# Sliding-window attention and routed experts: mask, maximum and exponential divided anew between TensorE, VectorE and ScalarE, projection steps spread over more slots, and a fourth row buffer

## The chip, the cores and the metric

One NeuronCore of a Trainium2 chip runs the whole program in one launch. The metric is device time in microseconds (us). Engines are written as the profile writes them: PE is TensorE (PEld its weight loads), DVE is VectorE, ACT is ScalarE, POOL is GpSimd, SP issues DMAs.

## What is computed

The input is 8 sequences of 512 tokens, width 256. Three stages follow one another:

```
encoder:   6 layers, single head, relu feed-forward of width 1024
attention: h = h + Attn(layernorm(h)); 16 heads of 16, keys at most 32 away
           scores = q k^T / 4;  scores = where(|i - j| <= 32, scores, -inf)
           attn = softmax(scores);  out = (attn v) Wo + bo
experts:   h = h + FFN(layernorm(h)); gate -> sigmoid, best 2 of 4 groups, best 4 of 16 experts
           routed = sum of 4 experts of silu(x w1) * (x w3) w2, weighted; shared = 2 experts for all rows
```

Products that need accuracy run as three passes over a high and a low part of each operand (`passes`, lines 34 to 36).

## The kernel before

The encoder (to about 1796 us) is not touched. `attention` treats the 8 sequences w = 0..7 one behind the other, each as 8 **units** n: a tile i = n // 2 of 128 queries times a half c = n % 2 of the heads (8 heads). All engines walk the same list of **slots**, one unit apart; within an engine the order is the order of the code, and semaphores tie the engines together. Slot s does, for unit s: `score` on PE, the maximum on DVE; for the unit one back, `exp` on ACT; two back, `turn_probs` (8 transposes) on PE; three back, `pT_copy` on ACT and `mix` (probabilities times values) on PE; four back, `divide` on DVE. With r = slot - 8w, each sequence has further steps: statistics and normalization of x ahead of r = -4, turning x (r = -4), projections of queries and keys (`project`), of values (`values`), output projection and second layer norm (r = 6 to 14), the gate's logits (`turn_y`, `logits`, r = 11 to 17) and the gate's top-k on DVE in five parts (r = 18 to 22). So steps of up to three sequences meet in a slot, which are numbered here by r mod 8.

The scores of a unit are 128 x 1024 in PSUM (`ps_s`, one buffer). `score` (line 1645) first multiplies an identity with the band of 0 and -1e30, two matmuls of 512 columns (line 1658), then adds q k^T by 32 matmuls of 64x64 tiles (line 1666). DVE takes the negative maximum of each head (`neg_max`, 1388) and adds it into an SBUF tile (`subtract_max`, 1393), and one ACTIVATE of 1024 columns takes the exponential (1271). PE's next `score` waits for `less_max`, which `subtract_max` raises. x is normalized by ACT for all four tiles in the slot r = -5 (`x_norm`, line 1258). Queries and keys use two PSUM banks, shared with the values and the turned x.

`routed` (line 1797 on) has 80 steps q of two 128-row blocks sorted by expert, then 32 steps of the shared experts. SP loads rows into `xb` (three buffers of 256 KB), stores the result, and in q = 12 to 19 loads the residual (`load_sums`, 8 loads of 512 KB). Ahead of step 0, five late experts' weights (15 + 6 loads with the shared ones) come in; DVE splits them (line 2021) before the first product.

Of the kernel before, what the change touches and what calls it, by code (L numbers as in the profile page):

```python
# [20 lines left out]
P = 128  # L21
LAYERS, D, DF, V = 6, 256, 1024, 8000
BATCH, T = 8, 512
TT = T // P
# [913 lines left out]
class Signals:  # L938


    def __init__(self, nc, ctx):
        self.all = []

        def sem(name):
# [3 lines left out]
        self.x_in, self.z_stored, self.back_in = ([sem(f"{n}{i}") for i in range(3)]  # L948
                                                  for n in ("x_in", "z_stored", "back_in"))
# [17 lines left out]
def attention(nc, ins, both, route, outer, hidden, sorted_x, y_dram, h_dram):  # L967
# [4 lines left out]
    with ctx:  # L972
# [10 lines left out]

        band_r, ident_r = sb("band_r", [P, 3, P], F32R), sb("ident_r", [P, P], F32R)
# [31 lines left out]
        band = pT[1][:, 0:3, :]  # L1016
# [53 lines left out]
        band_ready = sem("band_ready")  # L1070
# [9 lines left out]
        qm_ready, scores, less_max, negmax_ready = sem("qm_ready"), sem("scores"), sem("less_max"), sem("negmax_ready")  # L1080
# [31 lines left out]
        def _(sp):  # L1112
# [16 lines left out]
            for dst, name in ((band, "band"), (hmask[:, :], "hmask"),  # L1129
                              (before4[:, :, :], "before4"), (before16[:, :, :], "before16"),  # L1130
                              (bq[:, :], "bq"), (bk[:, :], "bk")):
                sp.dma_start(dst, ins[name]).then_inc(consts_in, 16)
# [88 lines left out]
        def _(act_e):  # L1221
# [33 lines left out]
            def x_norm(w, i):  # L1255
                act_e.wait_ge(nb_ready, w)
# [39 lines left out]
            for slot in range(FIRST_SLOT, LAST_SLOT + 1):  # L1296
# [7 lines left out]
                for w, r in active(slot):  # L1304
                    if w > 0 and r == -5:
                        for i in range(TT):
                            x_norm(w, i)
# [3 lines left out]
                    if r == -3:  # L1311
                        query(w, 0)
                        key(w, 0)
                    if r == -2:
                        values(w, 0)
                        query(w, 1)
                    if r == -1:
                        key(w, 1)
                        values(w, 1)
                    if r in (1, 3):  # L1320
                        values(w, (r + 3) // 2)
                    if r in (11, 15):
                        yT_high(w, (r - 11) // 4)
                    if r in (13, 17):
                        gate_exp_of(w, (r - 13) // 4)
                if slot + 4 in range(EXPERTS):
# [3 lines left out]
        def _(dve):  # L1330
# [23 lines left out]
            def x_shift(w):  # L1354

                dve.wait_ge(rs_ready, 4 * w)
                dve.wait_ge(x_ready, 4 * w)
                dve.scalar_tensor_tensor(out=nb[:, :], in0=mv[:, :, 0], scalar=-1.0, in1=rs[:, :], op0=ALU.mult,
                                         op1=ALU.mult).then_inc(nb_ready, 1)
# [207 lines left out]
            for slot in range(FIRST_SLOT, LAST_SLOT + 1):  # L1567
# [8 lines left out]
                if unit(slot):  # L1576
                    neg_max(*unit(slot))
                    subtract_max(*unit(slot))
# [4 lines left out]
                for w, r in active(slot):  # L1583
                    if w > 0 and r == -5:
                        x_shift(w)
# [20 lines left out]
        def _(pe):  # L1606
# [12 lines left out]
            def project(w, c, which):  # L1619
# [4 lines left out]
                elif c == 1:  # L1624
                    pe.wait_ge(v_ready, 4 * w + 1)
# [8 lines left out]
            def values(w, n):  # L1634
                pe.wait_ge(*((q_ready, 2 * w + 1), (q_ready, 2 * w + 2), (k_ready, 2 * w + 2),
# [10 lines left out]
            def score(w, n):  # L1646
# [5 lines left out]
                wait(pe, less_max, 8 * w + n)  # L1652
                if w == 0 and n == 0:
                    pe.wait_ge(band_ready, 2)

                kind = 0 if i == 0 else 2 if i == TT - 1 else 1
                for r in range(2):
                    pe.matmul(ps_s[:, HALF_C * r:HALF_C * r + HALF_C, :], ident_r[:, :],
                              band_r[:, kind, :].unsqueeze(1).broadcast_to([P, HALF_C, P]), start=True, stop=False,
                              skip_group_check=True)  # L1660
                for h in range(HALF_C):
                    for b in range(2):
                        first_key = window(2 * i + b)
                        for r in range(2):
# [3 lines left out]
                                          kf[w % 2][rows, c, first_key:first_key + WIN], start=False, stop=True,  # L1668
                                          skip_group_check=True)
# [93 lines left out]
            for slot in range(FIRST_SLOT, LAST_SLOT + 1):  # L1763
# [15 lines left out]
                for w, r in active(slot):  # L1779
# [3 lines left out]
                    if r == -3:  # L1783
                        project(w, 0, 0)
                        project(w, 0, 1)
                    if r == -2:
                        values(w, 0)
                        project(w, 1, 0)
                    if r == -1:
                        project(w, 1, 1)  # L1790
                        values(w, 1)
                    if r in (1, 3):
                        values(w, (r + 3) // 2)
# [10 lines left out]
def routed(nc, ins, both, route, signals, sorted_x, sorted_z, y_dram, h_dram, out):  # L1804
# [4 lines left out]
    with ctx:  # L1809
# [8 lines left out]
        xb = [sb(f"xb{i}", [P, 2, D]) for i in range(3)]  # L1818
# [386 lines left out]
```

## Time and profile before

| what | us |
|---|---|
| median of three runs (2714.78 to 2725.0) | 2716.16 |
| the profiled execution's own time | 2717.54 |
| its span | 2715.5 |
| first scores to last scores (attention) | 1821.0 to 2269.5 |
| first rows load of the experts' stage | 2336.6 |
| PE busy, share of the span | 2482.1, 91% |
| DVE, ACT, POOL busy | 2047.0 (75%), 1312.7 (48%), 1445.3 (53%) |

The profile is of one execution, which took 1.4 us more than the median; 2.04 us of it lie around the span. Busy times are unions over a whole span; the stages have different limits, so each is read by itself.

### The profile page before, as it was taken

How to read it: one execution, taken by the hardware profiler on the slowest of the kernel's cores; microseconds unless marked ns; L12 is line 12 of the kernel's file. 1: busy time of each engine (PE TensorE's matmuls, PEld its weight loads, DVE VectorE, ACT ScalarE, POOL GpSimd, SP SyncE). 2: the span in 40 equal slices, each digit the busy share in tenths (PEclk: the TensorE clock that was granted, in tenths of full speed). 3: DMA queues.
4: the chain of work that ended last, by engine and by line, in shares of the span. 5: the costliest groups of instructions: out<-in, count | busy, mean ns of one | idle time of the engine just before them, and what ended most of it. 6: DMA issues, size and time to landing. Idle time of an engine off the chain costs nothing. (4 is left out here: it accounts for less than half of the span.)

```text
span 2715.5 us, 57930 instructions
## 1 busy us (share of the span) xinstructions
PE 2482.1 (91%) x20168; PEld 2260.3 (83%) x20168; DVE 2047.0 (75%) x5262; ACT 1312.7 (48%) x2229; POOL 1445.3 (53%) x1326
## 2 busy tenths in 40 slices
PE   4999999999999999999999999968999878389997
PEld 3899989998999899998999899857777766389887
DVE  5777787778777877778777877746677776556878
ACT  2555555555555555555555555436444333256542
POOL 6555565567655655566655655543212246272645
PEclk8999999999999999999999999979999997699999
DMA  5110011101110111002100002021011013496854
GB/s 129 69 38 34 18 53 47 46 20 53 47 45 17 22 59 46 31 20 69 46 31 13 23 16 78 12 67 54 33 41 40 25 65 111 165 315 202 253 171 159
DMA packets 130735, 189.19 MB, mean 70 GB/s; under 512 B 13680, under 2 KB 105200, under 8 KB 130544
## 3 DMA queue, kind: packets, MB, share of 16 engines
q1 hardware_dynamic: 116720, 148.87, 16.3%
q0 software_dynamic: 13824, 37.77, 4.6%
q8 instruction: 121, 1.98, 0.3%
q14 instruction: 70, 0.57, 0.1%
HBM read 85.92 MB, written 74.97 MB: 59 GB/s over the span
## 5 line engine op out<-in xcount | busy, mean ns | idle before, releaser
L318 POOL TENSOR_TENSOR hid_lo<-hid,hid_hi 128x512 fp32r<-128x512 f32 x384 | 512.5, 1348 | 50.6 <-ACT hid_hi L413 49.8
L408 ACT ACTIVATE hid<-ps_hid,b 128x512 f32<-128x512 f32 x384 | 264.7, 689 | 424.3 <-PE ps_hid L36 335.7
L34 PE MATMUL ps_hid<-w_hi,hid_lo 128*128 128x256 f32 x1536 | 449.0, 292 | 3.6 <-POOL hid_lo L318 3.6
L35 PE MATMUL ps_hid<-w_lo,hid_hi 128*128 128x256 f32 x1536 | 436.4, 284 | 0.0
L36 PE MATMUL ps_hid<-w_hi,hid_hi 128*128 128x256 f32 x1536 | 435.7, 284 | 0.0
L340 POOL TENSOR_TENSOR rs<-ve,minus_half 128x1 f32<-128x1 f32 x192 | 130.6, 680 | 512.4 <-DVE ve L611 511.9
L34 PE MATMUL ps_hid<-h1T_hi,w_lo 128*128 128x512 f32 x768 | 307.1, 400 | 10.4 <-ACT hid L408 8.4
L34 PEld LDWEIGHTS ps_hid<-w_hi,hid_lo 128*128 128x128 f32 x1536 | 295.8, 193 | 15.3 <-issue 11.2
L35 PE MATMUL ps_hid<-h1T_lo,w_hi 128*128 128x512 f32 x768 | 302.7, 394 | 0.0
L36 PE MATMUL ps_hid<-h1T_hi,w_hi 128*128 128x512 f32 x768 | 301.3, 392 | 0.0
L35 PEld LDWEIGHTS ps_hid<-w_lo,hid_hi 128*128 128x128 f32 x1536 | 296.0, 193 | 0.0
L36 PEld LDWEIGHTS ps_hid<-w_hi,hid_hi 128*128 128x128 f32 x1536 | 295.6, 192 | 0.0
L418 ACT ACTIVATE ps_s<-ps_s 128x512 f32<-128x512 f32 x192 | 113.2, 589 | 327.3 <-PE ps_s L757 327.3
L413 ACT ACTIVATE hid_hi<-hid 128x512 fp32r<-128x512 f32 x384 | 242.8, 632 | 15.1
L623 DVE SCALAR_TENSOR_TENSOR state<-x,rs,be 128x256 f32 (+1 forms) x192 | 159.9, 833 | 92.0 <-POOL rs L340 86.5
L34 PE MATMUL ps_m<-v_hi,exp_lo 128*128 128x258 f32 x768 | 220.0, 286 | 7.5 <-DVE exp_lo L541 7.3
L35 PE MATMUL ps_m<-v_lo,exp_hi 128*128 128x258 f32 x768 | 218.2, 284 | 0.0
L36 PE MATMUL ps_m<-v_hi,exp_hi 128*128 128x258 f32 x768 | 218.1, 284 | 0.0
L336 POOL TENSOR_TENSOR rs<-ve,minus_half 128x1 f32<-128x1 f32 x196 | 132.5, 676 | 137.2 <-DVE ve L557 132.5
L566 DVE SCALAR_TENSOR_TENSOR h<-x,rs,be 128x256 f32<-128x256 f32 x192 | 162.0, 844 | 52.6 <-POOL rs L336 49.2
L1930 POOL DMA_INDIRECT f_back<-sorted_z,r_row x128 | 121.6, 950 | 146.7 <-DMA sorted_z<-f_zb 82.4
L34 PEld LDWEIGHTS ps_hid<-h1T_hi,w_lo 128*128 128x128 f32 x768 | 144.6, 188 | 36.5 <-ACT hid L408 11.5
(292 smaller groups left out, 7068.8 us busy)
## 6 DMA issues: line engine op xcount, KB each, us to landing
hraw<-state SPq DMA_DIRECT2D x48, 512.0 KB, 3.0
sorted_x<-zeros SPq DMA_DIRECT2D x20, 1024.0 KB, 5.5
f_xb<-sorted_x SPq DMA_DIRECT2D x80, 256.0 KB, 4.2
sorted_z<-f_zb SPq DMA_DIRECT2D x80, 256.0 KB, 3.5
w_raw<-in_w SPq DMA_DIRECT2D x12, 1024.0 KB, 10.1
w_raw<-in_moe SPq DMA_DIRECT2D x48, 128.0 KB, 2.3
y_dram<-a_y SPq DMA_DIRECT2D x8, 512.0 KB
w_raw<-y_dram SPq DMA_DIRECT2D x8, 512.0 KB, 6.3
```

What stands on the lines that cost most here:

```text
L34: pe.matmul(out, a[1], b[0], start=first, stop=False)
L35: pe.matmul(out, a[0], b[1], start=False, stop=False)
L36: return pe.matmul(out, a[0], b[0], start=False, stop=last)
L318: pool.tensor_tensor(hid_lo[:, f, :], hid[f % 2][:, :], hid_hi[:, f, :].bitcast(F32), ALU.subtract).then_inc(hid_lo_ready, 1)
L336: pool.tensor_tensor(rs1[:, i:i + 1], ve1[:, i:i + 1], minus_half[:, :], ALU.pow).then_inc(rs1_ready, 1)
L340: pool.tensor_tensor(rs2[:, i:i + 1], ve2[:, i:i + 1], minus_half[:, :], ALU.pow).then_inc(rs2_ready, 1)
L408: act.activation(hid[f % 2][:, :], ps_hid[f % 2][:, :], ACT.Relu, bias=b1[:, f:f + 1]).then_inc(hid_ready, 1)
L413: act.activation(hid_hi[:, f, :], hid[f % 2][:, :], ACT.Copy).then_inc(hid_hi_ready, 1)
L418: act.activation(ps_s[c][:, :], ps_s[c][:, :], ACT.Exp).then_inc(exp_ready, 1)
L566: dve.scalar_tensor_tensor(out=h1[par][:, i, :], in0=x1[:, i % 2, :], scalar=rs1[:, i:i + 1], in1=be1[:, :], op0=ALU.mult, op1=ALU.add).th ...
L623: dve.scalar_tensor_tensor(out=state[:, bass.ds(at, 1), i, :].rearrange("p b d -> p (b d)"), in0=x2[:, i % 2, :], scalar=rs2[:, i:i + 1], ...
L1930: pool.indirect_dma_start(out=back[t % 3][:, j, :], out_offset=None, in_=sorted_z[t // TILES], in_offset=bass.IndirectOffsetOnAxis(ap=rout ...
```

## The change

Five edits. (1) `score` on PE loses the two band matmuls; the q k^T matmuls start their own sums. DVE adds the band while it copies the scores from PSUM to SBUF (`mask_scores`), and PE's next `score` waits for that alone (`masked`). DVE takes the negative maximum from the SBUF tile, and ACT does eight exponentials of 128 columns, each with that head's maximum as bias. (2) x is normalized one tile in each of the slots r = -8 to -5, at the end of ACT's slot, with the shift computed tile by tile. (3) The projections stand at r = -3 (q0), -2 (k0, then q1), -1 (k1), and the values at r = 0, 1, 2, 3, where before it was q0 k0; v0 q1; k1 v1 and v2, v3 at r = 1, 3. q1 goes into the bank of k0 and waits for k0's copy by ACT in the same slot. (4) The rows of `routed` have four buffers, laid over `both.y` and `both.x`; the first four loads go ahead of the late experts'. (5) The residual loads move from SP to ACT's queue, one in every fourth step from q = 10. Band and identity copies for the band matmul go too.

```
+        self.x_in = [sem(f"x_in{i}") for i in range(4)]
-        band_r, ident_r = sb("band_r", [P, 3, P], F32R), sb("ident_r", [P, P], F32R)
+        band = sb("band", [P, 3, P])
...
             def x_norm(w, i):
-                act_e.wait_ge(nb_ready, w)
+                act_e.wait_ge(nb_ready, 4 * w - 4 + i + 1)
...
             def exp(w, n):
-                act_e.wait_ge(less_max, 8 * w + n + 1)
+                act_e.wait_ge(negmax_ready, 8 * w + n + 1)
                 weights = s[(8 * w + n) % 3]
-                act_e.activation(weights[:, :, :], weights[:, :, :], ACT.Exp).then_inc(probs, 1)
+                for h in range(HC):
+                    m = act_e.activation(weights[:, h, :], weights[:, h, :], ACT.Exp, bias=negmax[:, n % 2, h:h + 1])
+                m.then_inc(probs, 1)
...
-                dve.tensor_copy(band_r[:, :, :], band).then_inc(band_ready, 1)
-                dve.tensor_copy(ident_r[:, :], ident[:, :]).then_inc(band_ready, 1)
...
+            def mask_scores(w, n):
+                i = n // 2
+                dve.wait_ge(scores, 8 * w + n + 1)
+                wait(dve, pT_ps, 8 * w + n - 2)
+                kind = 0 if i == 0 else 2 if i == TT - 1 else 1
+                dve.tensor_tensor(s[(8 * w + n) % 3][:, :, :], ps_s[:, :, :],
+                                  band[:, kind, :].unsqueeze(1).broadcast_to([P, HC, P]), ALU.add).then_inc(masked, 1)
+
             def neg_max(w, n):
-                dve.wait_ge(scores, 8 * w + n + 1)
-                wait(dve, less_max, 8 * w + n - 1)
-                dve.tensor_reduce(negmax[:, n % 2, :], ps_s[:, :, :], AX_X, ALU.max, negate=True).then_inc(negmax_ready, 1)
-
-            def subtract_max(w, n):
-                dve.wait_ge(negmax_ready, 8 * w + n + 1)
-                wait(dve, pT_ps, 8 * w + n - 2)
-                dve.tensor_tensor(s[(8 * w + n) % 3][:, :, :], ps_s[:, :, :], negmax[:, n % 2, :].unsqueeze(2).broadcast_to([P, HC, P]),
-                                  ALU.add).then_inc(less_max, 1)
+                dve.wait_ge(masked, 8 * w + n + 1)
+                wait(dve, probs, 8 * w + n - 1)
+                dve.tensor_reduce(negmax[:, n % 2, :], s[(8 * w + n) % 3][:, :, :], AX_X, ALU.max,
+                                  negate=True).then_inc(negmax_ready, 1)
...
             def score(w, n):
-                wait(pe, less_max, 8 * w + n)
-                for r in range(2):
-                    pe.matmul(ps_s[:, HALF_C * r:HALF_C * r + HALF_C, :], ident_r[:, :],
-                              band_r[:, kind, :].unsqueeze(1).broadcast_to([P, HALF_C, P]), start=True, stop=False,
-                              skip_group_check=True)
+                wait(pe, masked, 8 * w + n)
...
-                                          kf[w % 2][rows, c, first_key:first_key + WIN], start=False, stop=True,
-                                          skip_group_check=True)
+                                          kf[w % 2][rows, c, first_key:first_key + WIN], start=True, stop=True)
...
                     if r == -3:
                         project(w, 0, 0)
+                    if r == -2:
                         project(w, 0, 1)
-                    if r == -2:
-                        values(w, 0)
                         project(w, 1, 0)
                     if r == -1:
                         project(w, 1, 1)
-                        values(w, 1)
-                    if r in (1, 3):
-                        values(w, (r + 3) // 2)
+                    if r in range(TT):
+                        values(w, r)
...
-        xb = [sb(f"xb{i}", [P, 2, D]) for i in range(3)]
+        xb = [buf[:, i:i + 2, :] for buf in (both.y, both.x) for i in (0, 2)]
...
             def load_rows(n):
-                wait(sp, xT_ps, n - 2)
+                wait(sp, xT_ps, n - 3)
...
-            load_rows(0)
+            for n in range(4):
+                load_rows(n)
             for e in range(LATE, EXPERTS):
                 load_expert(sp, ins, SHARED + e, late_raw[:, e - LATE, :], late_in)
-            load_rows(1)
-            load_rows(2)
...
             for q in range(-1, STEPS + 2):
...
+                if q - 10 in range(0, 4 * BATCH, 4):
+                    load_sums((q - 10) // 4)
```

ACT's queue in the slots 2 to 4 (r mod 8) of one sequence, before: `a_vw` is the copy of values, `y_tok` the normalized x, `a_pT` the copy of turned probabilities, `a_s` the exponential, `r_w_lo` from `a_ps_c` the turned o and y, from `a_ps_a` the turned x.

```order
L1276 ACTIVATE a_pT<-a_ps_p 128x1024
L1271 ACTIVATE a_s<-a_s 128x1024
L1286 ACTIVATE r_w_lo<-a_ps_c 128x512
L1265 ACTIVATE a_vw<-a_ps_a 128x32x16
L1258 ACTIVATE y_tok<-a_x,a_nb,a_rs 128x256 x4
L1276 ACTIVATE a_pT<-a_ps_p 128x1024
L1271 ACTIVATE a_s<-a_s 128x1024
```

The same place of the changed kernel, from slot 2 on:

```order
L1262 ACTIVATE a_vw<-a_ps_a 128x32x16
L1255 ACTIVATE y_tok<-a_x,a_nb,a_rs 128x256
L1275 ACTIVATE a_pT<-a_ps_p 128x1024
L1269 ACTIVATE a_s<-a_s,a_negmax 128x128 x8
L1285 ACTIVATE r_w_lo<-a_ps_c 128x512
L1262 ACTIVATE a_vw<-a_ps_a 128x32x16
L1255 ACTIVATE y_tok<-a_x,a_nb,a_rs 128x256
L1275 ACTIVATE a_pT<-a_ps_p 128x1024
L1269 ACTIVATE a_s<-a_s,a_negmax 128x128 x8
```

The four normalizations that stood together ahead of one `a_pT` now stand one each behind the values' copies, and every exponential is eight instructions.

PE at the join of slot 7 and slot 0 of a sequence, before (mix, turned y, scores, transposes, turned o, mix, scores):

```order
L1699 MATMUL a_ps_x<-a_vw,a_pT 64x17 x16
L1610 MATMUL a_ps_c<-ident,a_y 128x128 x4
L1658 MATMUL a_ps_s<-a_band_r,a_ident_r 128x512 x2
L1666 MATMUL a_ps_s<-a_kf,a_qm 64x128 x16
L1676 MATMUL a_ps_p<-ident,a_s 128x128 x8
L1718 MATMUL a_ps_c<-ident,zeros 128x128 x2
L1699 MATMUL a_ps_x<-a_vw,a_pT 64x17 x16
```

And in the changed kernel (the first of four like triples of the values' matmuls shown):

```order
L1689 MATMUL a_ps_x<-a_vw,a_pT 64x17 x16
L1609 MATMUL a_ps_c<-ident,a_y 128x128 x4
L1657 MATMUL a_ps_s<-a_kf,a_qm 64x128 x16
L1666 MATMUL a_ps_p<-ident,a_s 128x128 x8
L1708 MATMUL a_ps_c<-ident,zeros 128x128 x2
L34 MATMUL a_ps_a<-a_wv_hi,r_w_lo 128x256
L35 MATMUL a_ps_a<-a_wv_lo,r_w_lo 128x256
L36 MATMUL a_ps_a<-a_wv_hi,r_w_lo 128x256
```

The two 512-column matmuls are gone from between the small ones, and slot 0 has the first values' 12 matmuls, which stood in slot 6.

## Rows read from the trace of the kernel before

**Rows 1.** Engines by stage: busy us (instructions), PEclk, DMA share, GB/s.
```profile
1821.07:2269.45 448.38, 393.84 (x5601) 335.94 (x5599) 325.64 (x854) 201.70 (x293) 144.41 (x163) 0.95 0.14 47
...
2360.00:2605.00 245.00, 227.75 (x1857) 216.99 (x1856) 172.10 (x373) 141.23 (x310) 120.81 (x126) 1.00 0.78 249
```

**Rows 2.** The same view, eight slots: PE, PEld, DVE, ACT, POOL.
```profile
2007.19:2064.89 57.70, 51.88 (x743) 44.60 (x742) 43.10 (x120) 25.54 (x38) 12.47 (x16) 0.97 0.08 29
```

**Rows 3.** Waits of PE in those eight slots: us in total, times, longest.
```profile
PE a_ps_p L1676 <- ACT a_pT L1276: 4.9, 4, 2.6
PE a_ps_c L1610 <- DVE x_tok L1414: 0.7, 1, 0.7
```

**Rows 4.** Timeline, PE: starts of slots 4, 5 and 6, and slot 4's transposes.
```profile
2007.19 0.71 PE L1658 MATMUL a_ps_s<-a_band_r,a_ident_r 128*128 128x512 f32 x2
...
2011.57 1.94 PE L1676 MATMUL a_ps_p<-ident,a_s 128*128 128x128 f32 x8 [2.63 <-ACT a_pT L1276]
...
2016.23 0.73 PE L1658 MATMUL a_ps_s<-a_band_r,a_ident_r 128*128 128x512 f32 x2
...
2025.01 0.71 PE L1658 MATMUL a_ps_s<-a_band_r,a_ident_r 128*128 128x512 f32 x2
```

**Rows 5.** Timeline, PE, slot 1: band, scores, output projection, transposes; slot 2.
```profile
2045.83 0.73 PE L1658 MATMUL a_ps_s<-a_band_r,a_ident_r 128*128 128x512 f32 x2
...
2046.49 1.10 PE L1666 MATMUL a_ps_s<-a_kf,a_qm 64*64 64x128 f32 x32
...
2047.53 0.39 PE L34 MATMUL a_ps_c<-a_wo_hi,r_w_lo 128*128 128x256 f32 x1
...
2048.46 1.04 PE L1676 MATMUL a_ps_p<-ident,a_s 128*128 128x128 f32 x8
...
2053.25 0.71 PE L1658 MATMUL a_ps_s<-a_band_r,a_ident_r 128*128 128x512 f32 x2
```

**Rows 6.** Timeline, ACT, end of slot 3 and slot 4.
```profile
2007.47 0.60 ACT L1286 ACTIVATE r_w_lo<-a_ps_c 128x512 fp32r<-128x512 f32 x1 [6.43 <-PE a_ps_c L1610]
2007.97 0.59 ACT L1265 ACTIVATE a_vw<-a_ps_a 128x512 f32<-128x512 f32 x1
2008.45 2.07 ACT L1258 ACTIVATE y_tok<-a_x,a_nb,a_rs 128x256 f32<-128x256 f32 x4
2010.41 1.01 ACT L1276 ACTIVATE a_pT<-a_ps_p 128x1024 f32<-128x1024 f32 x1
2011.32 1.05 ACT L1271 ACTIVATE a_s<-a_s 128x1024 f32<-128x1024 f32 x1
```

**Rows 7.** Groups by form, ACT: total and mean ns of one, by shape.
```profile
L408 ACT ACTIVATE hid<-ps_hid,b 128x512 f32<-128x512 f32 x384 | 264.7, 689 | 424.3 <-PE ps_hid L36 335.7 <-POOL hid_lo L318 87.3
...
L418 ACT ACTIVATE ps_s<-ps_s 128x512 f32<-128x512 f32 x192 | 113.2, 589 | 327.3 <-PE ps_s L757 327.3
...
L1281 ACT ACTIVATE r_w_lo<-a_ps_c 128x256 fp32r<-128x256 f32 x32 | 12.3, 385 | 26.2 <-PE a_ps_c L1718 26.2
```

**Rows 8.** Timeline, DVE, slot 4: low part of y, maximum, subtraction, low part of o.
```profile
2008.11 0.69 DVE L1435 TENSOR_TENSOR r_w_lo<-a_ps_c,r_w_lo 128x512 fp32r<-128x512 f32 x1 [0.48 <-ACT r_w_lo L1286]
...
2012.44 1.22 DVE L1388 TENSOR_REDUCE a_negmax<-a_ps_s 128x8 f32<-128x1024 f32 x1
2013.69 1.22 DVE L1393 TENSOR_TENSOR a_s<-a_ps_s,a_negmax 128x1024 f32<-128x1024 f32 x1
...
2016.66 0.42 DVE L1409 TENSOR_TENSOR r_w_lo<-a_ps_c,r_w_lo 128x256 fp32r<-128x256 f32 x1
```

**Rows 9.** Engines by stretch: mix and logits, then the scores behind them.
```profile
2079.50:2082.80 3.30, 3.30 (x49) 2.83 (x48) 1.16 (x11) 0.00 (x0) 1.56 (x2) 1.00 0.39 159
2082.90:2086.30 3.40, 3.40 (x38) 2.42 (x38) 0.44 (x1) 3.21 (x5) 0.33 (x1) 0.51 0.00 0
```

**Rows 10.** Waits of PE, 2360 to 2700 us, in the experts' stage.
```profile
PE f_ps_x L2067 <- DMA f_xb<-sorted_x: 8.2, 9, 1.7
```

**Rows 11.** Timeline, SP: issue of two row loads.
```profile
2345.02 0.94 SPq L1879 DMA_DIRECT2D f_xb<-sorted_x  x2
```

More of the change, by code:

```diff
@@ L946, in sem @@
             return self.all[-1]
-        self.x_in, self.z_stored, self.back_in = ([sem(f"{n}{i}") for i in range(3)]
-                                                  for n in ("x_in", "z_stored", "back_in"))
+        self.x_in = [sem(f"x_in{i}") for i in range(4)]
+        self.z_stored, self.back_in = ([sem(f"{n}{i}") for i in range(3)] for n in ("z_stored", "back_in"))
         self.to_go_in, self.gone, self.acc_in, self.out_done = sem("to_go_in"), sem("gone"), sem("acc_in"), sem("out_done")
@@ L1079, in attention @@
         v_ps, v_ready = sem("v_ps"), sem("v_ready")
-        qm_ready, scores, less_max, negmax_ready = sem("qm_ready"), sem("scores"), sem("less_max"), sem("negmax_ready")
+        qm_ready, scores, masked, negmax_ready = sem("qm_ready"), sem("scores"), sem("masked"), sem("negmax_ready")
         probs, pT_ps, pT_ready = sem("probs"), sem("pT_ps"), sem("pT_ready")
@@ L1127, in load_to_go @@
                 sp.dma_start(to_go[w % 2], y_dram[w, :, :, :]).then_inc(to_go_in[w % 2], 16)
-            for dst, name in ((band, "band"), (hmask[:, :], "hmask"),
+            for dst, name in ((band[:, :, :], "band"), (hmask[:, :], "hmask"),
                               (before4[:, :, :], "before4"), (before16[:, :, :], "before16"),
@@ L1304, in _ @@
                 for w, r in active(slot):
-                    if w > 0 and r == -5:
-                        for i in range(TT):
-                            x_norm(w, i)
                     if r == -4:
@@ L1325, in _ @@
                         gate_exp_of(w, (r - 13) // 4)
+                for w, r in active(slot):
+                    if w > 0 and r + 8 in range(TT):
+                        x_norm(w, r + 8)
                 if slot + 4 in range(EXPERTS):
@@ L1576, in _ @@
                 if unit(slot):
+                    mask_scores(*unit(slot))
                     neg_max(*unit(slot))
-                    subtract_max(*unit(slot))
                 if slot == -2:
@@ L1583, in _ @@
                 for w, r in active(slot):
-                    if w > 0 and r == -5:
-                        x_shift(w)
+                    if w > 0 and r + 8 in range(TT):
+                        x_shift(w, r + 8)
                     if r == -4:
@@ L1624, in project @@
                 elif c == 1:
-                    pe.wait_ge(v_ready, 4 * w + 1)
+                    pe.wait_ge(q_ready, 2 * w + 1)
                 if w == 0:
@@ L1784, in _ @@
                         project(w, 0, 0)
+                    if r == -2:
                         project(w, 0, 1)
-                    if r == -2:
-                        values(w, 0)
                         project(w, 1, 0)
@@ L1790, in _ @@
                         project(w, 1, 1)
-                        values(w, 1)
-                    if r in (1, 3):
-                        values(w, (r + 3) // 2)
+                    if r in range(TT):
+                        values(w, r)
                 if unit(slot - 3):
@@ L2066, in turn_rows @@
                     for i in range(2):
-                        m = pe.transpose(ps_x[n % 2][:, k, i * P:(i + 1) * P], xb[n % 3][:, i, k * P:(k + 1) * P],
+                        m = pe.transpose(ps_x[n % 2][:, k, i * P:(i + 1) * P], xb[n % 4][:, i, k * P:(k + 1) * P],
                                          ident[:, :])
```

35 lines of the change are left out of this document (14 added, 21 removed).

## The prediction

> **What bounds it now.** By stages first [rows 1]: only attention (448 us for 64 units, 7.0 us each) and the experts' steps (245 us) are touched. In attention PE is busy 88% of the time, DVE 73%, ACT 45%: PE bounds most slots, and DVE is close. Eight slots, from one slot 4 to the next, [rows 2] take 57.7 us. PE waits 5.6 us in them: 4.9 for ACT's copy of turned probabilities, of which 2.63 in slot 4 alone [rows 4], and 0.7 for DVE's residual ahead of turned y [rows 3]. The cause: ahead of that copy ACT does four normalizations, 1.96 us [rows 6]. After this idle time the same eight transposes take 1.94 us [rows 4] where they take 1.04 in slot 1 [rows 5], since the granted clock was at its lower level, 1.2 GHz of 2.4; I put that loss at 1.7 us with the matmuls behind them. So PE's own work is 57.7 - 5.6 - 1.7 = 50.4 us, 6.3 per slot. DVE works 43.1 us, 45.4 with the gaps between its small dependent operations.
>
> **The parts.**
>
> *Band off PE.* Line 1658 to line 1666 is 0.66 us [rows 5]. 64 x 0.66 = 42 us of PE work go; per sequence PE is left with 50.4 - 5.3 = 45.1 us.
>
> *DVE.* Two passes of 1024 columns before, 1.22 us each, two after; the one from PSUM keeps its shape, the one from SBUF may differ. Both kinds take 1.22 today [rows 8], so I take no difference (bounds, an estimate: a tenth either way, 64 x 0.12 = 8 us of DVE work, of which the DVE-bound quarter of the slots would show 2). PE is let go after the first of them, 1.25 us earlier, which matters only where PE waits for DVE.
>
> *Eight exponentials.* From 256 to 512 columns an ACTIVATE goes from 385 to 589 ns, so 128 columns are 283; the bias adds 100 (689 against 589) [rows 7]. Behind one another they start 0.11 us sooner than their length (0.59 long, 0.48 apart) [rows 6]: 8 x 0.383 - 7 x 0.1 = 2.4 us against 1.05. That is +1.3 us per unit, 84 us of ACT time. Bounds: 2.0, and 4.0 if each were spaced as the normalizations, 0.49. ACT goes from 25.5 to 36 us of the sequence, so it doesn't bound by its sum; the exponentials have a slot's slack.
>
> *Normalizations spread.* The burst of 1.96 us goes, 0.49 us stands in four slots.
>
> *What comes late next.* I walked one sequence. ACT: 0.5 us for each copy of 512 columns and each normalization, 1.0 for `a_pT` [rows 6]. PE: scores 1.05, output projection 0.93, and 4.8 from the transposes to the end of slot 1 [rows 5], which I split by matmul counts into 0.9, 1.45 for a step of values (a projection has the same columns, 1.4), 1.05 for the mix and 1.35 for logits. In the even slots PE does only the scores (1.05; 1.7 with the band) between the end of the slot before and its transposes; ACT must do what is left over and then `a_pT`.
> - Slot 0: turned y, key, `a_pT`: 2.2, wait 1.2.
> - Slot 2: gate, values, x, `a_pT`: 2.2, wait 1.1.
> - Slot 4: turned y, values, x, `a_pT`: 2.6, wait 1.5, and mix 0.4 for DVE's `divide`.
> - Slot 5: DVE's chain from the start of slot 4: low y (at +0.9, [rows 8]), gate part 3.3, divide, two passes from +5.2, low x, low o, which ends at 2017.08, +9.9 [rows 4, 8]. PE's output projection of slot 5 needs it. Before, slot 4's 9.04 us and band and scores (1.7) put PE there at +10.7, so this chain was covered; now PE is there at +7.6 and waits 2.3 us.
> - Slot 6: query, `a_pT`: 0.7; q1 shares its bank with k0 and waits for eight exponentials, o and the key copy: 0.9.
>
> Together 8.1 us: 45.1 + 8.1 = 53.2 us, against 57.7. DVE's chain takes part of what the stall gives back: slots 4 and 5 go from 17.8 us [rows 4] to 15.4.
>
> *The clock.* From 2079.5 to 2082.8 PE was busy all the time, at 2.4 GHz, with the end of a projection, a mix of 17 columns and logits of 16, and then the scores ran at 1.2 GHz (0.51) [rows 9]. So small matmuls don't hold the clock, idle or not. The change takes 1024 dense columns out of just these places (mix, logits, scores, wait, transposes) and has a wait of about 1 us in four of them. I price a fall at 1.5 us, between the 0.9 of slower transposes [rows 4, 5] and the 1.7 above, and expect 1.7 per sequence that aren't hidden behind DVE: 53.2 + 2.6 = 55.8.
> The Trainium skill ("TensorE: Matmul & The Clock Gate", Part 4, PE-mode transpose) says that transposes do not count as PE-busy the way other matmuls do; by that rule the clock would fall at each of the five joins named in the second rival, and the sum would be 2732 instead of 2693.5. The trace neither agrees nor disagrees: no row parts transposes from the waits around them.
>
> *Sum for attention.* The sequences with all steps take 57.7 us here and up to 0.8 more where the clock falls once more; at 58.1: 4 x -2.3 = -9 for sequences 2 to 5. Sequence 1 has no gate on DVE in its slots, so its stall comes back more fully, against values moved in from elsewhere: -3. Sequence 0: two values' steps leave the start-up, its normalization burst goes, ACT has expert weights to copy: -5. Sequence 6 holds the first set's placement on DVE, which stays as it is: -2. Sequence 7 and the drain, DVE-bound, pay the longer exponentials: +1. Sum -18.
>
> *Experts.* PE waits 8.2 us for rows behind 2360 us [rows 10]. A fourth buffer lets each load go one step (3.0 us) earlier, and the longest of these waits is 1.7; the residual loads leave SP's queue, where they stand ahead of a row load in eight steps. I take 7.5 off. The late experts' loads are now behind three more row loads, issued every 0.47 us [rows 11]: +1.5 us before the first product (bounds 0 and 3). ACT's eight DMA issues lie in its idle time (if not: under 0.5 us each, 4 us). Sum -6.
>
> Total -24: 2717.5 - 24 = 2693.5. The profiled execution is 1.4 us above the median, which is within the runs' spread; I keep 2693.5.
>
> **Rivals.**
> - *The clock stays up.* No unhidden falls in five sequences: 5 x 2.6 = 13 us more, 2680. For it: the mean clock over eight slots is 0.97 now [rows 2], with 2.3 us of waits for `a_pT` outside slot 4 [rows 3, 4]. Against: [rows 9].
> - *The clock falls at each join* (slower than before or equal). Places: slots 7/0, 1/2, 3/4, 4/5, 5/6. Five falls at 1.5 us are 7.5 us per sequence instead of 2.6: 8 x 4.9 = 39 us, 2732. For it: [rows 9]. Against: the mean clock of 0.97 [rows 2], though two of the eight slots have nothing but scores, transposes and a mix today. The gain is gone from two further unhidden falls per sequence on.
> - *ACT becomes the bound.* If the eight instructions took 4.0 us, `a_pT` would come 0.6 us later in slots 1 and 3 and 1.6 in slot 6: 2.8 x 8 = 22 us back, 2715, no change. Against: the two spacings [rows 6].
> - *The walk is right but the small waits vanish*, since early slots give DVE and ACT time: up to 15 us more, 2678.
> - *The experts' stage gains nothing*, DMA share 0.78 [rows 1] being the limit there: 2701.
>
> **Numbers.** 0.5%, about what a measurement of this kernel can tell from no change, is 13.6 us: the bounds are 2702.6 and 2729.7. My forecast with its small variants (2686 to 2702) gets 0.40, clock up or waits vanishing (2665 to 2686) 0.25, ACT the bound 0.10 (no change), experts without gain 0.10 (0.04 of it faster), clock at each join 0.15 (0.09 slower). Faster 0.69, same 0.22, slower 0.09. The range leaves out a tenth at each end: 2671 to 2717.
>
> **What would show it.** In the changed profile: line 1657 without 1658, slots shorter by 0.66 where nothing waits; eight exponentials of about 0.38 us, 2.4 in a row; PE's transposes waiting for `a_pT` about 1 us in even slots and none of 2.6; PE's output projection in slot 5 waiting for DVE's low o about 2 us; sequences 2 to 5 at 54 to 57 us; PEclk in the stage at or under 0.95; PE waiting for rows under 2 us behind the first steps. I am wrong if the period of sequence 3 stays above 57.5 us, if the exponentials are spaced by more than 0.35 us, or if the clock in attention rises above 0.97.

## The result, and the profile after

The changed kernel takes 2690.53 us (median of 4 runs, 2684.07 to 2694.55) against 2717.15 for the kernel before: a ratio of 0.9895, 95% interval 0.9867 to 0.9923. The profiled execution is the fastest of the four, 2684.07 us with a span of 2682.3; the spans of the others follow their mean clock (2682.3 us at 0.964, 2688.2 and 2689.3 at 0.959, 2692.8 at 0.955). So sums below, made between two profiled executions, come out at about 33 us where the medians differ by 27.

Engines by stretch in the changed kernel (busy us of PE, PEld, DVE, ACT and POOL, then PEclk, DMA share, GB/s): the scores' span, eight slots from slot 4 of sequence 3 on (the sequences are numbered from 0), and a part of the experts' steps:

```profile
1816.17:2245.81 429.64, 364.79 (x5497) 323.38 (x5496) 330.59 (x875) 285.84 (x728) 146.00 (x164) 0.94 0.15 49
1997.20:2051.90 54.70, 47.32 (x725) 41.93 (x724) 43.14 (x122) 36.43 (x94) 12.70 (x17) 0.97 0.09 31
2337.00:2580.00 243.00, 232.88 (x1908) 222.75 (x1906) 175.81 (x383) 143.34 (x317) 118.71 (x123) 1.00 0.81 256
```

The span from the first to the last scores is 429.64 us, against 448.4 [rows 1], the eight slots 54.7 against 57.7 [rows 2]. PE is busy 29 us less in that span, not 42, and its clock is a little lower. PE's waits in the eight slots, in all, times, longest:

```profile
PE a_ps_p L1666 <- ACT a_pT L1275: 4.4, 4, 1.6
PE a_ps_c L34 <- DVE r_w_lo L1408: 1.9, 1, 1.9
PE a_ps_a L34 <- ACT a_kf L1250: 0.8, 1, 0.8
PE a_ps_x L1689 <- DVE a_o L1403: 0.2, 1, 0.2
```

The four waits for the copy of turned probabilities are still four, 4.4 us instead of 4.9, but the longest is 1.6 us instead of 2.6 [rows 3]. Two new ones stand beside them: the low part of o, from DVE (1.9), and q1 behind the copy of k0 (0.8). All together PE waits 7.3 us here, where it waited 5.6. The timeline of PE, slots 4 and 5 and the start of slot 6, shows where:

```profile
1997.20 1.10 PE L1657 MATMUL a_ps_s<-w_raw,a_qm 64*64 64x128 f32 x32
1999.93 1.07 PE L1666 MATMUL a_ps_p<-ident,a_s 128*128 128x128 f32 x8 [1.63 <-ACT a_pT L1275]
...
2003.45 1.10 PE L1657 MATMUL a_ps_s<-w_raw,a_qm 64*64 64x128 f32 x32
2006.47 0.39 PE L34 MATMUL a_ps_c<-a_wo_hi,r_w_lo 128*128 128x256 f32 x1 [1.91 <-DVE r_w_lo L1408]
...
2012.23 1.10 PE L1657 MATMUL a_ps_s<-w_raw,a_qm 64*64 64x128 f32 x32
```

ACT at the same place, end of slot 3 and slot 4 (compare [rows 6]):

```profile
1997.30 0.60 ACT L1285 ACTIVATE r_w_lo<-a_ps_c 128x512 fp32r<-128x512 f32 x1 [2.64 <-PE a_ps_c L1609]
1997.80 0.59 ACT L1262 ACTIVATE a_vw<-a_ps_a 128x512 f32<-128x512 f32 x1
1998.27 0.60 ACT L1255 ACTIVATE y_tok<-a_x,a_nb,a_rs 128x256 f32<-128x256 f32 x1
1998.76 1.02 ACT L1275 ACTIVATE a_pT<-a_ps_p 128x1024 f32<-128x1024 f32 x1
1999.67 2.44 ACT L1269 ACTIVATE a_s<-a_s,a_negmax 128x128 f32<-128x128 f32 x8
```

ACT idles 2.64 us until PE has turned y, then has three short steps and the copy; PE waits for these, and the exponentials come behind. And DVE in slot 4, mask, maximum and low part of o:

```profile
2002.09 1.21 DVE L1386 TENSOR_TENSOR a_s<-a_ps_s,a_band 128x1024 f32<-128x1024 f32 x1
2003.34 1.22 DVE L1392 TENSOR_REDUCE a_negmax<-a_s 128x8 f32<-128x1024 f32 x1
...
2006.00 0.41 DVE L1408 TENSOR_TENSOR r_w_lo<-a_ps_c,r_w_lo 128x256 fp32r<-128x256 f32 x1
```

In the experts' stage no wait of PE for rows is left behind the first one. The waits between 2290 and 2340 us are those for the first rows and for the late experts' weights:

```profile
PE f_ps_x L2057 <- DMA y_tok<-sorted_x: 18.3, 1, 18.3
PE f_ps_h L34 <- DVE r_w_lo L2011: 12.2, 1, 12.2
```

**Where 33 us went.** The first unit of scores, its band matmuls included, starts 4.9 us earlier (1821.07 and 1816.17), the scores' span is 18.7 shorter, and the stretch from the last scores to the first load of rows 2.6 shorter. So that load comes 26.2 earlier (2336.6 and 2310.4). The end is 33.2 earlier, so the experts' stage gives 7.0.

### The profile page after: what moved, and what is told of

It reads as the page before. It is cut to its first block and busy times, and to the rows that moved or that the text cites. A ratio compares the mean times of both kernels' runs of the same rounds, so it can differ in the third digit from the quotient of the medians.

```text
span 2682.3 us, 58163 instructions
## 1 busy us (share of the span) xinstructions
PE 2445.0 (91%) x20040; PEld 2241.3 (84%) x20040; DVE 2049.7 (76%) x5281; ACT 1397.2 (52%) x2677; POOL 1445.9 (54%) x1326
```

## The experiments

All runs together. Ratios are to the kernel before, run on the same chip (its medians beside e1 to e12 were 2718.2 to 2721.3). The last four columns are for the scores' span of each profiled run: its length, PE busy, the sum of PE's waits, and the time at the lower clock. The last is worked out from a view of stretches of 1 or 2 us: (1 - PEclk) times twice the stretch, summed (1.2 GHz reads as 0.5); it is good to about 1.5 us.

| kernel | median us | ratio (95%) | span | PE busy | PE waits | lower clock |
|---|---|---|---|---|---|---|
| before | 2717.15 | 1 | 448.4 | 393.8 | 54.3 | 44.4 |
| changed | 2690.53 | 0.9895 (0.9867 to 0.9923) | 429.6 | 364.8 | 64.7 | 51.3 |
| e1 edit 1 alone | 2717.16 | 0.9993 (0.9983 to 1.0003) | 450.5 | 381.0 | 69.2 | 106.4 |
| e2 edits 2, 3 alone | 2704.17 | 0.9939 (0.9925 to 0.9952) | 442.9 | 399.3 | 42.8 | 41.0 |
| e3 edits 4, 5 alone | 2710.17 | 0.9963 (0.9949 to 0.9976) | 449.7 | 396.5 | 53.0 | 51.3 |
| e4 all but edit 1 | 2694.22 | 0.9909 (0.9893 to 0.9924) | 437.0 | 393.8 | 42.3 | 30.8 |
| e5 one exponential | 2680.66 | 0.9859 (0.9835 to 0.9882) | 426.0 | 361.5 | 64.3 | 44.4 |
| e6 band's PE work back | 2688.55 | 0.9889 (0.9867 to 0.9911) | 433.3 | 389.9 | 42.5 | 20.5 |
| e7 low o early | 2695.22 | 0.9914 (0.9893 to 0.9936) | 442.7 | 385.9 | 56.8 | 100.6 |
| e8 q1 late | 2683.22 | 0.9868 (0.9846 to 0.9890) | 432.6 | 374.5 | 57.9 | 80.3 |
| e9 zeros, two pairs | 2695.38 | 0.9913 (0.9899 to 0.9926) | 439.1 | 376.5 | 62.5 | 61.4 |
| e10 e7 and e8 | 2689.38 | 0.9883 (0.9864 to 0.9902) | 438.4 | 380.8 | 57.6 | 91.6 |
| e11 e10, three pairs | 2679.70 | 0.9857 (0.9842 to 0.9872) | 425.6 | 372.1 | 53.4 | 44.4 |
| e12 e4 with e7 and e8 | 2685.82 | 0.9865 (0.9848 to 0.9881) | 430.9 | 389.8 | 40.4 | 27.3 |

### e1 to e4: the edits apart

e1 is the kernel before with edit 1 alone (the `+` lines of `mask_scores`, `neg_max`, `exp` and `score` in the diff).

> The kernel before with edit 1 alone: band added by DVE, maximum from SBUF, eight exponentials; normalizations still four in one slot, values where they were, three row buffers. Theory (PE, ACT and DVE take turns as the last): 0.66 us come off only in the four of eight slots in which PE waits for nothing (1, 5, 7 and part of 3); in slots 0, 4 and 6 PE waits that much longer for a_pT. About -2.3 us per sequence, -18 in all: 2699 (ratio 0.993). Rival A (PE work is what counts): 64 x 0.66 = -42: 2675 (0.985). Rival B (ACT's longer exponentials behind the burst of normalizations cost what PE gives): 2717, 1.000.

e2 has edits 2 and 3 alone.

> The kernel before with edits 2 and 3 alone (normalizations one per slot, values at r = 0 to 3, projections spread), band on PE and one exponential kept. Theory: the 2.6 us wait of slot 4 and its low clock go, but PE's scores of slot 5 now wait for DVE's subtraction behind the gate part (slot 4 about 7.7 us long instead of 9.0), and small waits of 0.5 us stand in the even slots: about -2.5 us per sequence, -15 in all: 2702 (0.9945). Rival (the stall is all there is): 7 x 4.3 = -30: 2687 (0.989).

e3 has edits 4 and 5 alone.

> The kernel before with edits 4 and 5 alone (four row buffers, first four loads ahead of the late experts', residual loads on ACT's queue). Theory: PE's waits for rows (8.2 us) go, the first product comes 1 to 1.5 us later: -7, 2710 (0.9975). Rival (those waits moved to DMA bandwidth, the changed kernel's 7 us come from elsewhere): 0. The number of PE waits for rows behind the first step should be 0.

e4 is the changed kernel with the band left on PE: edits 2 to 5.

> The changed kernel without edit 1: edits 2 to 5 on the kernel before. Theory: the sum of the two runs beside it, -22: 2695 (0.992), so that edit 1 is worth only 5 to 10 us of the changed kernel's gain although it takes 42 us of PE work away. Rival (PE work counts): 2715 or more, edit 1 being most of the gain.

Measured: e2, e3 and e4 came out within 2.2 us of what was expected; e1 did not: 42 us of PE work taken away gave nothing that can be measured. Two lines of e1's waits of PE over the scores' span:

```profile
PE a_ps_p L1667 <- ACT a_pT L1275: 48.2, 30, 3.8
PE a_ps_s L1658 <- DVE a_s L1387: 5.5, 1, 5.5
```

and the same two of e4:

```profile
PE a_ps_p L1675 <- ACT a_pT L1276: 16.9, 24, 1.9
PE a_ps_s L1657 <- DVE a_s L1392: 15.8, 11, 5.2
```

In the kernel before they are 30.8 and 19.0 us. Edit 1 does release the bank of scores earlier (19.0 to 5.5), but PE then stands longer before ACT's burst of normalizations (30.8 to 48.2), and the time at the lower clock more than doubles. With the burst spread (e4) edit 1 does better, but not by much: from 0.9909 to 0.9895, with intervals that overlap. The two profiled runs lie further apart, 7.4 us in the scores' span, but the changed kernel's is the fastest of its four.

Sequence 3 shows where edit 1 brings something, since it has the same 3.4 us at the lower clock in both kernels, all in slot 2. It takes 56.95 us in e4 and 54.52 in the changed kernel. Slots 1, 3 and 7, in which PE waits for nothing, are each 0.5 to 0.6 us shorter, and slots 0, 2 and 6 each 0.2 to 0.4. Slots 4 and 5 together take 15.0 us in both, as the starts of slots 4, 5 and 6 of e4 show (the changed kernel's are 1997.20, 2003.45 and 2012.23, above):

```profile
1997.83 0.71 PE L1657 MATMUL a_ps_s<-a_band_r,a_ident_r 128*128 128x512 f32 x2
...
2005.43 0.70 PE L1657 MATMUL a_ps_s<-a_band_r,a_ident_r 128*128 128x512 f32 x2 [1.28 <-DVE a_s L1392]
...
2012.88 0.71 PE L1657 MATMUL a_ps_s<-a_band_r,a_ident_r 128*128 128x512 f32 x2
```

So of the 5.3 us of PE work that edit 1 takes off a sequence, 2.4 come through where the clock is the same. In sequences 1, 2 and 6 the changed kernel is 0.8 to 1.0 us longer than e4: it spends 6.8, 13.6 and 17.1 us at the lower clock there, e4 0, 6.8 and 13.6. Taken one by one, the shares add up: 0.0007 + 0.0061 + 0.0037 = 0.0105, the gain of the whole.

### e5: are the eight exponentials what edit 1 pays?

```
-                for h in range(HC):
-                    m = act_e.activation(weights[:, h, :], weights[:, h, :], ACT.Exp, bias=negmax[:, n % 2, h:h + 1])
-                m.then_inc(probs, 1)
+                act_e.activation(weights[:, :, :], weights[:, :, :], ACT.Exp).then_inc(probs, 1)
```

> The changed kernel with one exponential of 1024 columns in place of the eight of 128; it doesn't subtract the maximum, so that part of the softmax is left out. Theory: edit 1 brings little because ACT's eight exponentials (3.2 us from first to last instruction's end at most, 2.4 in my walk, against 1.05) push ACT's copy of turned probabilities behind PE: PE waits for a_pT 35.1 us in the scores' span in the changed kernel, 18.6 in e4 (band on PE, one exponential). With one exponential these waits go back to about 20 us and the time falls by 12 to 15 us, to about 2677. Rival: the time taken off PE is bound by DVE's two passes and by the lower clock (51.3 us at the lower level against 30.8 in e4), not by ACT: then a_pT waits turn into others and the gain is 4 us at most, 2687 or more.

Measured: the mechanism failed. The exponential is short again, and PE's wait stays. e5's group of exponentials (total, mean ns), and its wait for `a_pT` over the scores' span:

```profile
L1268 ACT ACTIVATE a_s<-a_s 128x1024 f32<-128x1024 f32 x62 | 65.8, 1061 | 5.0 <-DVE a_negmax L1390 5.0
```

```profile
PE a_ps_p L1664 <- ACT a_pT L1273: 32.9, 31, 3.0
```

The changed kernel has 151.5 us of them, and this wait:

```profile
L1269 ACT ACTIVATE a_s<-a_s,a_negmax 128x128 f32<-128x128 f32 x496 | 151.5, 396 | 2.1 <-DVE a_negmax L1392 2.1
```

```profile
PE a_ps_p L1666 <- ACT a_pT L1275: 33.4, 31, 3.0
```

86 us of ACT work less, and 0.5 us of waits. (The 35.1 and 18.6 us in the expectation, and the 12.9 in e7's, count one more wait, behind the scores' span.) The timeline above says why: ACT's copies wait for PE (2.64 us idle), and PE for the copies; the exponentials lie in ACT's slack behind them. The slots of sequence 3 are the same to 0.3 us. The medians still differ by 10 us, the profiled runs by 1.8; sequence 2 takes 55.5 us instead of 59.1, with 3.4 us at the lower clock instead of 13.6. So the eight exponentials don't cost through waits; whether they cost through the clock stays open with 4 runs each, whose intervals overlap.

### e6: what is PE time worth?

```
                 wait(pe, masked, 8 * w + n)
+                if w == 0 and n == 0:
+                    pe.wait_ge(none_ready, 1)
+                for r in range(2):
+                    pe.matmul(ps_s[:, HALF_C * r:HALF_C * r + HALF_C, :], none_r[:, :],
+                              none_r[:, :].unsqueeze(1).broadcast_to([P, HALF_C, P]), start=True, stop=False,
+                              skip_group_check=True)
```

`none_r` holds zeros, and the scores are added to them.

> The changed kernel with the two 512-column matmuls per unit put back ahead of the scores (a product of zeros, so 42 us of PE work and nothing else comes back; DVE and ACT keep the work of edit 1). Theory: PE time is worth only part of itself here: of 0.66 us per unit about half lies in PE's waits (35.1 us for a_pT, 12.9 for the low part of o), so +10 to +18 us, about 2704. Rival A: the dense matmuls hold the clock up, so that they cost nothing or less: 2692 or under, with under 35 us at the lower clock against 51.3. Rival B: PE time is worth itself: +42 us, 2732.

Measured: 2688.55, by the median 2 us under the changed kernel: no difference. Rival A. The lower clock's time is under its 35 us, 20.5. The scores' span in e6, and the busy time of the scores' tile alone (PE, PEclk, DMA share, GB/s):

```profile
1815.95:2249.22 433.27, 389.85 (x5624) 328.99 (x5623) 330.62 (x880) 286.02 (x730) 146.64 (x165) 0.98 0.14 50
1815.95:2249.22 433.27, 113.78 (x2144) 0.98 0.14 50
```

The latter in the changed kernel:

```profile
1816.17:2245.81 429.64, 75.01 (x2016) 0.94 0.15 49
```

The ledger from the changed kernel to e6: the scores' tile +38.8 us, all other matmuls -13.7 (25.1 in all), since they run at the higher clock more often, waits -22.2; together +2.9, and the span is 3.6 longer. So of 39 us of work on PE a third is given back by the clock and nearly three fifths by waits that it fills. Read backwards, that is what became of edit 1's gain.

e6 against e4 shows the other half of edit 1, that PE is let go after DVE's first pass. In sequence 3 of e4 PE waits 1.28 us for the bank of the scores ahead of slot 5; in e6 that wait is gone, and PE waits 1.28 us for the low part of o right behind those scores. Slots 4 and 5 take 15.0 us in e6 too:

```profile
1995.03 0.71 PE L1658 MATMUL a_ps_s<-a_none_r 128*128 128x512 f32 x2
...
2004.38 0.39 PE L34 MATMUL a_ps_c<-a_wo_hi,r_w_lo 128*128 128x256 f32 x1 [1.28 <-DVE r_w_lo L1411]
...
2010.06 0.71 PE L1658 MATMUL a_ps_s<-a_none_r 128*128 128x512 f32 x2
```

In all three kernels DVE's low part of o lets PE's output projection start 9.3 to 9.4 us after the start of slot 4 (2006.47 in the changed kernel, 2007.19 in e4, 2004.38 in e6). So DVE's chain sets the length of these two slots, with the band on PE or not, and what edit 1 frees in them becomes waits.

### e7 and e8: two waits taken away

e7 moves DVE's low part of o ahead of four other steps:

```
                     neg_max(*unit(slot))
+                for w, r in active(slot):
+                    if r in (6, 8, 10, 12):
+                        oT_low(w, (r - 6) // 2)
...
-                    if r in (6, 8, 10, 12):
-                        oT_low(w, (r - 6) // 2)
```

> The changed kernel with DVE's low part of o put right behind the negative maximum, ahead of the low parts of x, the normalized y and the statistics of the next x. Theory: the wait of PE's output projection in slot 5 (1.91 us in sequence 3, 12.9 us over the span) is DVE's order, so it falls to about 0.5 per sequence and the time by 6 to 10 us, to about 2683. Rival: the slot-5 wait is covered by the next copy of turned probabilities anyway, so PE waits for a_pT in slot 5 or 6 instead, and the time moves by under 3 us.

e8 moves q1, on PE and, in the same way, its copy on ACT:

```
                     if r == -2:
                         project(w, 0, 1)
-                        project(w, 1, 0)
                     if r == -1:
+                        project(w, 1, 0)
                         project(w, 1, 1)
```

> The changed kernel with the projection q1 one slot later (r = -1, ahead of k1), so that it no longer waits in its slot for ACT's copy of k0. Theory: the wait of 0.8 us of slot 6 goes, but slot 7 now has two projections and ACT two copies ahead of the copy of turned probabilities that slot 0 waits for already: -6 + 3 = -3 us, 2687. Rival: slot 6 waits for a_pT instead and slot 0 waits 0.5 longer: +4 us, 2695.

Measured: e7's wait does go, as the waits of PE over the scores' span show:

```profile
PE a_ps_p L1667 <- ACT a_pT L1275: 29.6, 25, 3.1
PE a_ps_c L34 <- DVE a_x L1413: 6.0, 5, 2.3
```

Of the 10.5 us for the low part of o 2.3 are left. Part of it comes back as a wait for DVE's residual (`a_x`), 6.0 us instead of 2.3; in sequence 3 that is 0.94 us ahead of the logits of slot 5. And yet 8 us of waits less don't make the kernel faster. The lower clock takes it: 100.6 us of it instead of 51.3. In sequences 3 and 4 slot 2 now spends 6.8 us at 1.2 GHz instead of 3.4 and takes 8.4 us instead of 6.7, and slot 6, which spent none, takes 9.6 instead of 8.1. In slot 2 that is 3.4 us more at the lower clock and 1.7 us longer: half. The Trainium skill ("TensorE: Matmul & The Clock Gate", Terms, on the throttle time of the profile) prices it at that time multiplied by one less the clock's ratio, which is the same half; slot 2 of this run agrees. Where PE has a wait, it comes out cheaper. In e7's slots 5 and 6 of sequence 3 together 6.9 us more at the lower clock go with 1.8 us more of length, as waits change there too. And slot 2 of e5, without and with 3.4 us at the lower clock (sequences 2 and 3), is only 0.6 us longer, since the wait ahead of the transposes falls from 1.23 to 0.42 us:

```profile
1927.46:1933.47 6.01, 4.78 (x87) 4.41 (x86) 4.66 (x12) 4.28 (x8) 1.61 (x3) 1.00 0.00 0
1983.00:1989.59 6.59, 6.17 (x87) 5.64 (x86) 4.48 (x11) 4.28 (x8) 1.40 (x3) 0.74 0.00 0
```

e8 is 3.8 us quicker than expected by the medians (2683.2), though its profiled run, 2687.4, is its slowest; its interval overlaps that of the changed kernel. In sequence 3 slot 6 gets 1.6 us shorter, slots 0 and 7 0.6 and 1.4 longer. Slot 2 spends 6.8 us at the lower clock instead of 3.4, and slots 5 and 6, which spent none, 3.4 each. e8 shows a fall at its clearest; the stretches are mix and logits, then the scores and transposes behind them, at two places:

```profile
2070.80:2073.28 2.48, 2.48 (x46) 2.43 (x45) 0.76 (x5) 0.00 (x0) 1.31 (x2) 1.00 0.37 149
2073.28:2076.60 3.32, 3.30 (x40) 2.93 (x40) 1.31 (x2) 3.21 (x9) 1.04 (x1) 0.52 0.02 5
2097.94:2100.42 2.48, 2.48 (x45) 2.43 (x45) 1.58 (x11) 0.00 (x0) 1.63 (x3) 1.00 0.00 0
2100.42:2103.80 3.38, 2.81 (x38) 2.44 (x38) 1.53 (x2) 3.27 (x9) 0.47 (x1) 0.54 0.01 2
```

and the first of them in PE's timeline:

```profile
2070.80 1.11 PE L1689 MATMUL a_ps_x<-a_vw,a_pT 128*64 128x17 f32 x32
2071.84 0.28 PE L34 MATMUL a_ps_c<-a_wg_hi,r_w_lo 128*128 128x16 f32 x1
...
2073.28 1.93 PE L1657 MATMUL a_ps_s<-a_kf,a_qm 64*64 64x128 f32 x32
2075.22 1.83 PE L1666 MATMUL a_ps_p<-ident,a_s 128*128 128x128 f32 x8
```

PE never waits from 2070.80 to the end of these transposes, and the scores that take 1.10 us elsewhere take 1.93.

### e9 to e11: zeros at chosen places

```
+            def keep(w, n):
+                if w == 0:
+                    pe.wait_ge(none_ready, 1)
+                wait(pe, masked, n)
+                for r in range(2):
+                    pe.matmul(ps_s[:, HALF_C * r:HALF_C * r + HALF_C, :], none_r[:, :],
+                              none_r[:, :].unsqueeze(1).broadcast_to([P, HALF_C, P]), start=True, stop=True)
...
                     mix(*unit(slot - 3))
+                for w, r in active(slot):
+                    if r in (13, 17):
+                        keep(w, min(slot + 1, 8 * BATCH))
```

> The changed kernel with two 512-column matmuls of zeros (0.46 us at the full clock) put between the mix and the gate's logits, twice per sequence (slots 1 and 5). In e6, e7 and e8 the lower clock begins within 1 us of the end of mix and logits (32 matmuls of 17 columns and 12 of 16, 2.3 us in all) or in the stretch of slots 4 and 5 that has only scores, transposes, mix and waits. Theory: dense columns between mix and logits hold the clock: slot 2 of sequences 3 to 5 has no time at the lower clock (now 3.4 us of it per sequence), the sum over the scores' span falls from 51.3 to 30 us or less, and the time stays or falls by up to 6 us although PE gets 7 us more work: 2687. Rival: the fall in slot 2 comes from the wait of 0.7 to 1.2 us in slot 2 itself (PE idle before the transposes), so the low time stays near 50 us and the time rises by 2 to 5 us.

e10 is e7's and e8's edits together.

> The two moves of e7 and e8 together in the changed kernel (DVE's low part of o right behind the maximum, projection q1 one slot later), without any filling. Theory: each move shortens waits, and the clock takes back what they give: waits of PE in the scores' span fall by about 15 us against the changed kernel, but the lower clock lasts 80 us or more, as in both alone (100.6 and 80.3), so the time is 2680 to 2690. Rival: the two moves add up without the clock, -10 us and more: under 2680.

e11 is e10 with `keep` as above, and in addition:

```
                 if unit(slot):
+                    if slot % 8 == 5:
+                        keep(slot // 8, slot)
                     score(*unit(slot))
```

> e10 with the filling of e9 and a further pair of zero matmuls ahead of the scores of slot 5, so three pairs of 512-column matmuls per sequence, 11 us of PE work over the program. Theory: the clock stays up in slots 1, 2, 5 and 6 of most sequences (time at the lower clock under 35 us, against 80 or more in e10), and the waits taken away by the two moves now count: 2670, 12 to 18 us under e10. Rival: the fill costs its own length and the falls come elsewhere: e10 plus 5 to 10 us.

Measured: e9 came out against its theory. Slot 2 of sequences 3 to 5 still spends 3.4 us at the lower clock each, and slot 5, which spent none, now 3.4 as well (10.8 us instead of 8.8). The time is 5 us above the changed kernel's median. So the fall after mix and logits isn't undone by 0.46 us of zeros between them. e10's time and clock are as expected (2689.4, 91.6 us at the lower clock), but its waits are 7 us less than the changed kernel's, not 15. e11 has it halved, to 44.4, with none in slots 0 to 5 of sequences 1 to 3, and is 9.7 us faster than e10 by the medians (the intervals overlap by 0.0008), less than the 12 to 18 expected. Its scores' span and its two longest waits:

```profile
1815.90:2241.48 425.58, 372.09 (x5540) 328.06 (x5539) 331.57 (x870) 284.47 (x727) 145.89 (x164) 0.95 0.15 50
```

```profile
PE a_ps_p L1678 <- ACT a_pT L1277: 37.3, 29, 3.1
PE a_ps_s L1669 <- DVE a_s L1389: 5.5, 1, 5.5
```

PE is given 11 us more work and is busy 8.7 us less. Which of the three pairs does it, and why two of them don't in e9, was not separated.

### e12: the two moves without edit 1

The edits of e7 and e8 on e4.

> The two moves of e10 (low part of o behind the second DVE pass, q1 one slot later) on e4, so without edit 1: PE adds the band, ACT takes one exponential, and no matmuls of zeros. Theory: the band's 1024 columns per unit do here what the zeros do in e6 and e11, so the lower clock stays under 45 us (30.8 in e4) and the moves count; but PE waits for DVE's second pass in slot 4 (15.8 us of such waits in e4), which edit 1 takes away, so it ends between e4 (2694.2) and e11 (2679.7): 2687, and about 7 us of e11's lead is edit 1's earlier release of the scores' bank. Rival: edit 1 is worth nothing once the clock is held: 2681 or less. Second rival: the moves bring nothing with the band on PE: 2693 or more.

Measured: 2685.82, as expected. Its waits of PE over the scores' span:

```profile
PE a_ps_p L1676 <- ACT a_pT L1276: 21.0, 25, 1.9
PE a_ps_s L1658 <- DVE a_s L1392: 16.6, 11, 6.6
```

The second line is the wait that edit 1 takes away. The interval of e12's ratio overlaps those of e11 and of the changed kernel: with the band left on PE and one exponential, two moved steps get as far as the change does, or further. e11 is the fastest kernel here that computes the whole reference, 0.9857 (0.9842 to 0.9872); it beats the kernel before, and by 11 us in the medians the changed kernel, though the two intervals overlap by 0.0005.

## Why the prediction was right, and where not

- **The time.** 2693.5 was forecast and 2690.5 measured, inside the range, on the side given 0.69.
- **The walk of one sequence** held for the full sequences without a second fall of the clock. Forecast were 53.2 us, and 55.8 with the clock; sequence 3 takes 54.5 with one fall: 6.0, 6.9, 6.6, 6.0, 6.3, 8.8, 8.1, 6.0 us for slots 0 to 7. Slots 4 and 5 were forecast at 15.4 together and take 15.0. The waits were forecast at 1.2, 1.1, 1.5 with 0.4, 2.3 (DVE's chain) and 0.7 with 0.9 for slots 0, 2, 4, 5 and 6, and are 1.23, 0.35, 1.63 with 0.23, 1.91 and 0.83 with 0.84 in sequence 3; where slot 2 runs at the full clock its wait is 1.23 (e5, sequence 2). Sequences 3, 4 and 5 are 3.2, 3.8 and 3.2 us shorter than before, and sequence 2 is 0.6 longer, with three falls of the clock in it: together -9.5 against -9.
- **The other sequences.** Sequence 0 and the start-up were mis-sized: -5 forecast, -9.3 measured (4.9 ahead of the first scores, 4.4 in the sequence). Sequence 1 gives -2.4 (-3), sequence 6 -3.0 (-2). Sequence 7 and the drain to the first load of rows were put at +1 and give -2.0: the sequence is 0.6 longer, but the drain 2.6 shorter, although each exponential is longer. So attention gave 26.2 in the profiled run, not 18. That run is 6.5 us under the median, at the highest clock of the four, so a large part of these 8 us may be its own.
- **The experts' stage**: -7.0 against -6. The waits for rows behind the first steps are gone (forecast 7.5 of 8.2), and the late experts cost 1.15 us (26.2 less 25.05 at the first product) where 1.5 was forecast. e3 alone gives 10 us.
- **Eight exponentials**: 396 ns each and 2.44 in a row (383 and 2.4). That they have a slot's slack is confirmed by e5, against my later theory. The maximum takes 1.22 us from SBUF as from PSUM.
- **The clock.** Half right. A stretch of small matmuls without a wait can be followed by a fall (2.48 us of them in e8). That they "don't hold the clock" was more than its row showed: in sequences 3 to 5 of the changed kernel mix and logits stand in slots 1 and 5 alike, and only slot 2 has time at the lower clock. A fall was priced at 1.5 us. It costs 1.6 in slot 5 (10.38 us in sequence 2, 8.78 in sequence 3), 1.0 in slot 6 (9.12 and 8.10) and 0.6 in slot 2 (e5), where the rest lies in a wait. And 1.7 falls per sequence was a mean over an uneven thing: one in each of sequences 3 to 5 (3.4 us at the lower clock), three in sequence 2 (13.6 us), which at 59.1 us is outside the 54 to 57 of the prediction. So it is in part luck that the four sequences add up to the -9 forecast. The rival that it falls at each join didn't come. e7, one step of DVE moved, comes nearest, with 13.6 us at the lower clock in each of sequences 2 to 5, and stays far from its 2732 us.
- **The step that failed** is "Band off PE ... per sequence PE is left with 50.4 - 5.3 = 45.1 us", as the reason of the gain. The full 5.3 us were credited, and 8.1 us of waits and 2.6 us of clock were charged against all five edits together, without asking which edit they belong to. With the band left on PE (e4) sequence 3 has 4.6 us of waits instead of 7.0, and it is 2.4 us longer, not 5.3. Over the scores' span PE works 29 us more and waits 22.4 less, the span is 7.4 us longer in the profiled runs, and the medians differ by 3.7. e6 says the same from the other side. The sum came out and hid that more than half of what edit 1 takes off PE goes into waits and into the lower clock. Alone, edit 1 gives nothing that can be measured; most of the gain is edits 2 and 3 (0.61%) and 4 and 5 (0.37%). The prediction's own numbers show part of it, if the sequence is walked once more with the band on PE: each of the four waits for the copy of turned probabilities would be 0.66 us shorter and the one for DVE in slot 5 1.3, together 3.9 of the 5.3 us (an estimate).

## What to carry to other kernels

Before taking work off the engine that is busy most, walk the slots with and without it: where another engine's chain sets the length of a slot (slots 4 and 5 here), the freed time becomes waits, and only a slot without a wait gets shorter by all of it. Walk each edit of a bundle alone, since a sum that is right can hold an edit that brings little. And on TensorE compare the waits and the time at the lower clock together: an edit that shortens one can lengthen the other.

## What was not expected of the hardware

- PE work that is useless to the result (39 us of zeros, e6) cost 3.6 us in the span and nothing in the medians.
- With 8 us of waits taken away (e7) the time at the lower clock rose from 51.3 to 100.6 us.
- A fall came after 2.48 us in which PE was busy all the time (e8), with matmuls of 16 and 17 columns alone; at the second place PE has no wait from 2093.57 on, 6.8 us before the fall. The Trainium skill ("TensorE: Matmul & The Clock Gate", Part 1, HAM oscillation) traces such falls to idle gaps of TensorE in the kernel it describes; here the row shows one with no gap ahead of it, and the row decides.
- One program's runs differ by 10 us with the mean clock (changed kernel, 0.955 to 0.964), so a difference of a fifth of a per cent, as between e6 and e4, is not told with four runs each.
